# Two AdaLN/FFN layers on one core: no backward sum in the recurrence, a new order of gates, exponentials and row tiles, and unit products ahead of the first layer

## The chip, the cores and the metric

The kernel runs on one core of a Trainium2 chip. Its engines work side by side and wait for each other by semaphores: TensorE (matrix products and transposes; PE in the profile), VectorE (DVE), ScalarE (ACT), GpSimd (POOL), and SyncE (SP), which here only starts transfers. The metric is the time of one launch on the device, in microseconds (us), as the median of several runs.

## The reference

The input `x` is (2, 1024, 256), that is 2048 tokens of 256 channels. Two layers follow, each a conditioner and a feed-forward part, with residual sums around them:

```python
x = x + L0_ffn(L0_cond(x, cond, weight), W_in, b_in, W_out, b_out)
x = x + L1_ffn(L1_cond(x, cond, W_f, b_f, W_i, b_i, W_h, b_h), gate_weight, shared..., experts...)
```

`L0_cond` is a modulated product with a 256 x 256 matrix. `L0_ffn` is a quantized 256-1024-256 network with Gelu: its input and its hidden layer are rounded to 16 bits by the maximum over the whole tensor, so that nothing of the second product can start before the last Gelu's maximum is known. `L1_cond` is a gated recurrence along the sequence, written with cumulative sums:

```python
forget, inp = sigmoid(x W_f + b_f), sigmoid(x W_i + b_i)
gate_sum = forget + inp + EPS
log_ret = log(forget / gate_sum + EPS);  L = cumsum(log_ret)          # along the sequence
new_info = inp / gate_sum * (x W_h + b_h)
hidden = cumsum(exp(L[last] - L[t - 1]) * new_info) + exp(L) * initial_hidden
```

`L1_ffn` is a mixture of experts: a shared SwiGLU expert (inner width 938) for all tokens, and 8 routed experts of which each token takes 2, chosen by a softmax over `hidden @ gate_weight`.

## The kernel before

The order of each engine's work is written out by hand, and every wait is a semaphore wait in that order; an engine that waits holds all that is queued behind it.

**First layer.** Channels lie on the 128 partitions (DC = 2 chunks), tokens along the free dimension in NB = 4 blocks of 512. TensorE forms the conditioner's output, ScalarE drains it into `x0` (L598), VectorE and GpSimd take its maximum. TensorE transposes the first weights (L1329) and ScalarE drains these (L603). After the scale `gsc` is known, ScalarE rounds the four blocks of `x0` (L608), VectorE splits each into two float16 halves (L878, L879), and TensorE runs 32 groups of four products of 512 columns (L1344). ScalarE applies Gelu to each group (L613, Gelu table loaded ahead of the first), and VectorE takes the maximum of each (L916). When all are in, a second round of scales follows and the second product (L1356).

**Recurrence.** Eight units of work `n` = 0 to 7 (`rec_at`), four for each batch of 1024 tokens: for each, TensorE makes three gate products (L1379, into banks 0 to 2 or 3 to 5 of PSUM by the parity of `n`) and transposes two row tiles of the first layer's output (L1387), which ScalarE drains (`gates(n)`, L634 to L636, with the sigmoid table; `drain_x1r(n)`, L643) and SyncE stores. VectorE adds the gates (`add_gates`, L1009 and L1010) and multiplies (`times_gate`, L1017). For each batch and each chunk of channels ScalarE takes two logarithms (`logs`, L649 and L650), VectorE a forward scan into `hT` (`run_logs`, L1023) and a backward scan with a subtraction into `fgate` (`run_logs_back`, L1031 and L1032), ScalarE the two exponentials (`exp_first`, L656; `exp_back`, L662), VectorE product, scan and sum (`sum_terms`, L1042 to L1044), which gives the hidden rows (`hid_ready`). Sigmoid, logarithm, exponential, Gelu and Silu each come with a load of ScalarE's table when the kind changes. One unit of the shared expert's weights is split in between (`weight_high(SHARED_SLOT, 0, (7,))`, `low_halves`).

**Row tiles.** 16 tiles of 128 tokens. TensorE turns four at a time (`turn_rows`, L1364), ScalarE drains them (`drain_rows`, L681), VectorE scales them and splits them into halves (`make_rows`, L1051 to L1066). The first four are turned after the eighth unit of the recurrence, the others in the loop over the shared expert's tiles, at `ROWS = {2: 4, 5: 8, 7: 12}`.

**Shared expert.** A loop over k = 0 to 15, one tile each: TensorE makes gate and up products (L1421, 24 of 469 columns), turns the next tile's input (`turn_x`, L1412), does the down product of tile k - 2 (L1444) and turns the hidden layer of tile k - 1 (`turn_h`, L1455). ScalarE applies Silu (L720), drains the next input (`drain_x`, L666), sums (`sum_h`, L725), drains the result (L730) and the hidden layer (`high_h`, L734), and normalizes (L738). VectorE multiplies (`times_up`, L1187), makes scales (`h_scales`, L1191 to L1196) and the low half (`low_h`, L1210). Within it the second batch's recurrence is finished: scans at `SCANS = (0, 1)`, exponentials at `EXPS = 2`, terms at `TERMS = (3, 4)`, logits (L1395) after k = 0 and at `LOGITS = 5`, then choosing, weighing and placing at k = 6, 8 and 9. When the place of each row is known (L1170), GpSimd sends the rows to their experts' places in 32 scatters (L572), and the 39 routed tiles follow.

## Time and profile before

| | |
|---|---|
| median of 3 runs | 679.11 us (678.61 to 681.8) |
| the profiled execution's own time | 680.38 us |
| its span in the profile | 678.6 us |
| TensorE busy | 608.5 us, 90% |
| VectorE busy | 469.1 us, 69% |
| ScalarE busy | 466.3 us, 69% |
| GpSimd busy | 162.2 us, 24% |
| mean granted clock of TensorE | 0.962 of full |

The time is that of the whole launch; the span runs from the first to the last record of the profile and is a little shorter. Busy shares are means over stages that have different limits. The granted clock has two levels, 1.0 (2.4 GHz) and 0.5 (1.2 GHz); a number in between is a mean over a stretch. In a timeline, an instruction's start, its duration, its engine and line, what it writes and reads, and in brackets the engine's idle time before it and who ended that; equal instructions in a row are merged, with their count.

### The profile page before, as it was taken

To read this page: it belongs to the slowest core of one execution; us is meant where nothing else is said; L and a number is where in the kernel's file an instruction comes from. 1 tells how busy PE (TensorE), PEld (TensorE's weight loads), DVE (VectorE), ACT (ScalarE), POOL (GpSimd) and SP (SyncE) were. 2 spreads that over 40 slices of the span, in tenths; PEclk is the share of its full clock that TensorE was granted. 3 is DMA by queue.
4 is the path that set the end of the run, shared out by engine and by line. 5 is a ranking of instruction groups with operands and counts; after the bars stand their busy time and mean duration, and the time that the engine had idled before them with its cause. 6 is when DMAs were issued, how large, how long until landed. Compare 5 with 4: busy or idle time off the path is not lost.

```text
span 678.6 us, 12477 instructions
## 1 busy us (share of the span) xinstructions
PE 608.5 (90%) x3728; PEld 378.4 (56%) x3729; DVE 469.1 (69%) x961; ACT 466.3 (69%) x680; POOL 162.2 (24%) x192
## 2 busy tenths in 40 slices
PE   5696989976988999886995999999999999999984
PEld 2342334434645666544653666666666666666653
DVE  1898998799857568776855767768677686733330
ACT  1688964977494564567847778687787877866661
POOL 2060000000022212766233222222222222222222
PEclk9899899988989899998997999999999999999997
DMA  8990005010002811345844443112221221121112
GB/s 287 375 314 0 1 0 206 32 46 17 1 8 55 324 13 21 107 82 145 315 93 118 121 154 85 31 31 31 31 31 32 34 36 31 31 32 16 17 16 23
DMA packets 26448, 56.74 MB, mean 84 GB/s; under 512 B 3344, under 2 KB 22672, under 8 KB 25008
## 3 DMA queue, kind: packets, MB, share of 16 engines
q1 hardware_dynamic: 16896, 44.74, 19.4%
q0 software_dynamic: 9520, 11.61, 11.1%
q8 instruction: 17, 0.28, 0.2%
q14 instruction: 15, 0.12, 0.1%
HBM read 37.44 MB, written 18.89 MB: 83 GB/s over the span
## 4 chain that ended last, share of the span: by engine, by line
PE 60%; DVE 15%; ACT 8%; issue 7%; POOL 5%; DMA 5%; POOLq 0%; SPq 0%; DVEq 0%; ACTq 0%
PE ps L1421 28%; PE ps L1444 14%; PE ps L1455 5%; POOL moved_rows L572 4%; PE ps L1344 4%; PE ps L1318 2%; PE ps L1379 2%; DMA out_rows<-yb,idx 2%; DVE weight_slots L944 2%; ACT h_T L734 1%; DVE work L1187 1%; DVE weight_slots L1043 1%; DVE weight_slots L940 1%; PE ps L1412 1%; DVE h_T L1210 1%
## 5 line engine op out<-in xcount | busy, mean ns | idle before, releaser
L1421 PE MATMUL ps<-weight_slots,xT 128*128 (+1 forms) x1320 | 279.6, 368 | 4.6 <-ACT weight_slots L681 3.0
L1421 PEld LDWEIGHTS ps<-weight_slots,xT 128*128 128x128 f16 x1320 | 130.0, 99 | 135.1 <-issue 8.7
L552 POOL DMA_INDIRECT out_rows<-yb,idx x55 | 87.3, 1586 | 355.6 <-ACT yb L730 288.4
L1444 PE MATMUL ps<-weight_slots,h_T 128*128 (+1 forms) x1155 | 140.0, 278 | 18.7 <-DVE h_T L1213 18.7
L1444 PEld LDWEIGHTS ps<-weight_slots,h_T 128*128 128x128 f16 x1155 | 112.1, 99 | 35.6 <-issue 14.9
L1187 DVE TENSOR_TENSOR work<-work,ps 128x938 f32<-128x938 f32 x55 | 62.2, 1131 | 61.9 <-PE ps L1421 52.7
L1210 DVE TENSOR_TENSOR h_T<-ps,h_T 128x896 f16<-128x896 f32 x55 | 59.9, 1089 | 54.9 <-ACT h_T L734 54.7
L725 ACT ACTIVATE work<-work 128x938 f32<-128x938 f32 x55 | 54.1, 984 | 53.8 <-DVE work L1187 53.8
L673 ACT ACTIVATE weight_slots<-weight_slots,wscale (+1 forms) x64 | 56.8, 893 | 21.0 <-DVE wscale L904 16.3
L666 ACT ACTIVATE xT<-ps 128x512 f16<-128x512 f16 x55 | 32.8, 596 | 52.8 <-PE ps L1412 52.7
L720 ACT ACTIVATE work<-ps,gup_inv 128x938 f32<-128x938 f32 x55 | 57.0, 1037 | 10.3 <-PE ps L1421 10.2
L547 POOL COPY idx<-dst 128x1 int32 (+1 forms) x55 | 49.1, 893 | 48.7 <-DMA out_rows<-work 48.7
L738 ACT ACTIVATE hn<-work,h_inv 128x938 f32<-128x938 f32 x55 | 59.1, 1074 | 2.1 <-DVE h_inv L1194 2.1
L734 ACT ACTIVATE h_T<-ps 128x1024 f16<-128x1024 f32 x55 | 56.1, 1020 | 5.9 <-PE ps L1455 5.8
L884 DVE TENSOR_REDUCE part_max<-weight_slots 128x1 f32 (+2 forms) x36 | 59.1, 1659 | 0.7 <-issue 0.3
L963 DVE SCALAR_TENSOR_TENSOR weight_slots<-weight_slots,wscale (+2 forms) x56 | 55.8, 1002 | 3.0 <-ACT weight_slots L673 1.1
L1455 PE MATMUL ps<-ident,hn 128*128 128x128 f32 x440 | 57.0, 273 | 0.0
L1455 PEld LDWEIGHTS ps<-ident,hn 128*128 128x128 f32 x440 | 49.7, 141 | 0.6
L1379 PE MATMUL ps<-weight_slots 128*128 128x512 f32 x96 | 43.7, 605 | 0.0
L1356 PE MATMUL ps<-weight_slots 128*128 128x512 f16 x128 | 31.1, 402 | 9.2 <-DVE weight_slots L944 9.2
L730 ACT ACTIVATE yb<-ps,y_scale 128x256 f32<-128x256 f32 x55 | 25.4, 462 | 15.6 <-issue 6.6
L572 POOL DMA_INDIRECT moved_rows<-weight_slots,slot_of x32 | 32.0, 1000 | 14.4 <-issue 9.1
(202 smaller groups left out, 654.0 us busy)
## 6 DMA issues: line engine op xcount, KB each, us to landing
weight_slots<-in_experts SPq DMA_DIRECT2D x9, 2900.0 KB, 10.7
moved_rows<-weight_slots SPq DMA_DIRECT2D x1, 5070.0 KB, 29.1
xin<-moved_rows SPq DMA_DIRECT2D x39, 130.0 KB, 2.1
weight_slots<-in_x_t SPq DMA_DIRECT2D x4, 512.0 KB, 7.3
out_rows<-work SPq DMA_DIRECT2D x16, 128.0 KB, 1.8
weight_slots<-in_w_in_t SPq DMA_DIRECT2D x1, 1024.0 KB, 10.3
weight_slots<-in_w_out SPq DMA_DIRECT2D x1, 1024.0 KB, 10.9
out_rows<-yb,idx POOLq DMA_INDIRECT x55, 3.8
```

The costliest lines, as they stand in the source:

```text
L552: G.indirect_dma_start(out, bass.IndirectOffsetOnAxis(ap=idx[:, u:u + 1], axis=0), yb[:, u, :], None, compute_op=ALU.add).then_inc(added, 16)
L572: G.indirect_dma_start(moved, bass.IndirectOffsetOnAxis(ap=slot_of[:, choice, t:t + 1], axis=0), rows[:, t, :], None).then_inc(sent, 16)
L720: A(silu, gate_ps, ACT.Silu, scale=gup_inv[:, bass.ds(k, 1)]).then_inc(silu_ready, 1)
L734: A(h_T[:, 0].rearrange("p c t -> p (c t)"), ps[:, 4 * BANK:6 * BANK], ACT.Copy).then_inc(hT_high, 1)
L738: A(hn[:, 0:I], h, ACT.Copy, scale=h_inv[:, 2:3])
L884: V.tensor_reduce(part_max[:, down, half:half + 1], pairs[:, :, I:PAIR] if down else pairs[:, :, 0:I], AX.XY, ALU.max, apply_absolute_valu ...
L1187: V.tensor_tensor(h.rearrange("p (b n) -> p b n", b=2), silu, up_ps, ALU.mult).then_inc(h_ready, 1)
L1210: V.tensor_tensor(h_T[:, 1, 0:IC - 1].rearrange("p c t -> p (c t)"), ps[:, 4 * BANK:4 * BANK + n], h_T[:, 0, 0:IC - 1].rearrange("p c t -> ...
L1379: ins = M(bank(a + g), recw[:, g, c, o * P:(o + 1) * P], x1[:, c, b * BLK:(b + 1) * BLK], start=(c == 0), stop=(c == DC - 1))
L1421: ins = M(bank(2 * which + b, 0, HALF), xT[:, part, c, :], Wh[:, bass.ds(at + (a + low * I + b * HALF), HALF)], start=(c == 0 and part == ...
L1444: M(bank(6, 0, D), h_T[:, part, c, :], Wh[:, bass.ds(at + (a + low * DU), D)], start=(c == 0 and part == 0 and low == 0), stop=False)
L1455: ins = nc.tensor.transpose(bank(4, c * P, P), hn[:, c * P:(c + 1) * P], ident[:])
```

## The change

- The backward scan is gone. `run_logs_back` copies the first column and adds the forward sums, shifted by one, to the logarithms of the gate sum; the exponential then takes scale -1 and the last forward sum as its bias. So `exp_back` now comes before `exp_first`, which overwrites these sums, and the two have separate semaphores.
- `sum_terms` is cut in two: the product, and the scan with the sum (`add_terms`). In the loop the product is placed ahead of the scales of tiles 3 and 4.
- ScalarE's order for batch 0: the fifth block's gates (`gates(4)`) ahead of all exponentials, the weight unit behind them; row tiles in two pairs; the logarithms of batch 1 in two places; `gates(7)` behind the first tile's input.
- TensorE turns the first two row tiles ahead of the eighth unit of the recurrence, the next two within tile 0; ahead of them it does 12 products of the unit matrix with itself, whose result nobody reads.
- 22 such products stand ahead of the first layer's products, and a Gelu of one column ahead of the rounding.
- At k = 5 the hidden layer of tile 4 is turned and drained ahead of the row tiles; `make_rows` writes the scales behind the row halves.

```diff
+        def row_at(t):
+
+            return (6 + t, D) if t < 2 else (4 if t < 4 else t // 2 % 2, t % 2 * D)
...
+            A(dinv[:, 0, 0:1], dinv[:, 0, 0:1], ACT.Gelu)
             act.wait_ge(gsc_ready, 1)
...
             def exp_first(batch, c):
-                act.wait_ge(logs_run, batch * DC + c + 1)
+                act.wait_ge(back_ready, batch * DC + c + 1)
                 A(hT[:, c, t], hT[:, c, t], ACT.Exp).then_inc(exps_ready, 1)
...
-                A(fgate[:, c, t], fgate[:, c, t], ACT.Exp).then_inc(exps_ready, 1)
+                A(fgate[:, c, t], fgate[:, c, t], ACT.Exp, bias=hT[:, c, (batch + 1) * SEQ - 1:(batch + 1) * SEQ],
+                  scale=-1.0).then_inc(back_ready, 1)
...
-            exp_first(0, 0)
-            weight_high(SHARED_SLOT, 0, (7,))
             gates(4)
             drain_x1r(4)
-            exp_back(0, 0)
-            exp_first(0, 1)
-            exp_back(0, 1)
-            for n in (5, 6):
-                gates(n)
-                drain_x1r(n)
-            drain_rows(0)
-            gates(7)
+            for c in range(DC):
+                exp_back(0, c)
+            for c in range(DC):
+                exp_first(0, c)
+            weight_high(SHARED_SLOT, 0, (7,))
+            gates(5)
+            drain_x1r(5)
+            drain_x1r(6)
+            drain_rows(0, 2)
+            gates(6)
+            logs(1, 0)
             drain_x1r(7)
             drain_x(0)
-            for c in range(DC):
-                logs(1, c)
+            gates(7)
+            drain_rows(2, 2)
+            logs(1, 1)
...
+                if k == LOGITS:
+                    high_h(k - 1)
                 if k in ROWS:
                     drain_rows(ROWS[k])
-                if k >= 1:
+                if k >= 1 and k != LOGITS:
                     high_h(k - 1)
...
-                back = fgate[:, c, t][:, ::-1]
-                then(V.tensor_tensor_scan(back, back, gsum_whole(batch, c)[:, ::-1], 0.0, ALU.add, ALU.subtract))
-                V.tensor_tensor(fgate[:, c, t], fgate[:, c, t], gsum_whole(batch, c), ALU.subtract)\
-                    .then_inc(info_ready, 1)
+                log_sum = gsum_whole(batch, c)
+                past = hT[:, c, batch * SEQ:(batch + 1) * SEQ - 1]
+                V.tensor_copy(fgate[:, c, t][:, 0:1], log_sum[:, 0:1])
+                V.tensor_tensor(fgate[:, c, t][:, 1:SEQ], past, log_sum[:, 1:SEQ], ALU.add).then_inc(info_ready, 1)
...
-                dve.wait_ge(exps_ready, 2 * m + 2)
+                dve.wait_ge(back_ready, m + 1)
                 i = cand[:, c, t]
-                then(V.tensor_tensor(i, i, fgate[:, c, t], ALU.mult))
+                V.tensor_tensor(i, i, fgate[:, c, t], ALU.mult).then_inc(terms_ready, 1)
+
+            def add_terms(batch, c):
+
+                t = slice(batch * SEQ, (batch + 1) * SEQ)
+                m = batch * DC + c
+                i = cand[:, c, t]
+                dve.wait_ge(terms_ready, m + 1)
                 then(V.tensor_tensor_scan(fgate[:, c, t], i, i, 0.0, ALU.add, ALU.bypass))
+                dve.wait_ge(exps_ready, m + 1)
...
-            low_halves(SHARED_SLOT, 0, (7,))
-            sum_terms(0, 0)
-            sum_terms(0, 1)
+            for c in range(DC):
+                sum_terms(0, c)
+                add_terms(0, c)
+            add_gates(4)
+            add_gates(5)
             dve.wait_ge(consts, 12)
...
-            for n in (4, 5):
-                add_gates(n)
+            low_halves(SHARED_SLOT, 0, (7,))
             make_rows(0, 2)
             for n in (6, 7):
                 add_gates(n)
-            make_rows(2, 2)
             for n in (4, 5, 6, 7):
                 times_gate(n)
+            make_rows(2, 2)
...
+                if k in TERMS:
+                    sum_terms(1, TERMS.index(k))
...
                 if k in TERMS:
-                    sum_terms(1, TERMS.index(k))
+                    add_terms(1, TERMS.index(k))
...
+            pe.wait_ge(x0_ready, 5)
+            pe.wait_ge(consts, 12)
+            for _ in range(22):
+                M(bank(4), ident_h[:], ident_h[:].unsqueeze(1).to_broadcast([P, 4, P]), start=True, stop=True)
             pe.wait_ge(win_ready, 4)
...
+                if n == NB * DC - 1:
+                    pe.wait_ge(rows_raw, 2)
...
-            for n in range(NB * DC):
+            for n in range(NB * DC - 1):
                 recurrence(n)
+            pe.wait_ge(gates_done, NB * DC - 2)
+            keep_warm(3, 12)
+            pe.wait_ge(hid_ready, DC)
+            pe.wait_ge(x1r_ready, T - 2)
+            turn_rows(0, 2)
+            recurrence(NB * DC - 1)
             pe.wait_ge(gates_done, NB * DC - 1)
-            pe.wait_ge(hid_ready, DC)
-            turn_rows(0)
-            pe.wait_ge(gates_done, NB * DC)
             pe.wait_ge(x1r_ready, T)
...
                 gate(k, shared, k == 0)
+                if k == 0:
+                    pe.wait_ge(gates_done, NB * DC)
+                    turn_rows(2, 2)
                 up(k, shared, k == 0)
...
+                if k == LOGITS:
+                    turn_h(k - 1)
                 if k in ROWS:
                     pe.wait_ge(silu_ready, k + 1)
                     pe.wait_ge(hid_ready, DC if ROWS[k] < T // 2 else BATCH * DC)
                     turn_rows(ROWS[k])
-                if k >= 1:
+                if k >= 1 and k != LOGITS:
                     turn_h(k - 1, k == 1)
```

## Rows read from the trace of the kernel before

**Rows 1.** The page's slices: TensorE's granted clock in tenths, 17 us each.
```profile
PEclk9899899988989899998997999999999999999997
```

**Rows 2.** Short stretches: times, length, busy time of five engines, PEclk, DMA share, GB/s.
```profile
29.50:30.00 0.50, 0.00 (x0) 0.00 (x0) 0.00 (x0) 0.50 (x1) 0.00 (x0) 0.50 1.09 335
...
36.00:36.50 0.50, 0.50 (x3) 0.16 (x2) 0.50 (x2) 0.50 (x2) 0.50 (x1) 0.75 1.09 335
...
142.00:142.50 0.50, 0.50 (x2) 0.19 (x1) 0.50 (x3) 0.50 (x2) 0.00 (x0) 0.94 0.00 0
```

**Rows 3.** Timelines of the first layer: TensorE, ScalarE, VectorE.
```profile
24.67 1.91 PE L1329 MATMUL ps<-ident,weight_slots 128*128 128x128 f32 x16
32.43 29.66 PE L1344 MATMUL ps<-weight_slots 128*128 128x512 f16 x128 [5.84 <-issue]
...
29.10 4.63 ACT L608 ACTIVATE weight_slots<-weight_slots,big,sc 128x1024 f32<-128x1024 f32 x4 [1.59 <-DVE gsc L873]
34.37 1.28 ACT L613 ACT_TABLE_LOAD   x1 [0.64 <-PE ps L1344]
35.67 27.23 ACT L613 ACTIVATE weight_slots<-ps,bia,gsc 128x512 f32<-128x512 f32 x32
...
42.52 15.06 DVE L916 TENSOR_REDUCE small<-weight_slots 128x1 f32<-128x512 f32 x25
...
62.94 0.69 DVE L916 TENSOR_REDUCE small<-weight_slots 128x1 f32<-128x512 f32 x1 [0.18 <-ACT weight_slots L613]
```

**Rows 4.** Timeline of VectorE in the recurrence of batch 0.
```profile
132.81 2.29 DVE L1031 TENSOR_TENSOR_SCAN weight_slots<-weight_slots 128x1024 f32<-128x1024 f32 x1
135.14 1.23 DVE L1032 TENSOR_TENSOR weight_slots<-weight_slots 128x1024 f32<-128x1024 f32 x1
...
148.16 1.22 DVE L1042 TENSOR_TENSOR weight_slots<-weight_slots 128x1024 f32<-128x1024 f32 x1
149.41 2.29 DVE L1043 TENSOR_TENSOR_SCAN weight_slots<-weight_slots 128x1024 f32<-128x1024 f32 x1
151.74 1.28 DVE L1044 SCALAR_TENSOR_TENSOR weight_slots<-weight_slots,cond 128x1024 f32<-128x1024 f32 x1
```

**Rows 5.** Timeline of ScalarE in the recurrence and up to the first Silu.
```profile
132.37 1.28 ACT L656 ACT_TABLE_LOAD   x1
...
135.35 1.28 ACT L634 ACT_TABLE_LOAD   x1
...
139.05 1.28 ACT L662 ACT_TABLE_LOAD   x1
...
158.92 0.60 ACT L666 ACTIVATE xT<-ps 128x512 f16<-128x512 f16 x1 [1.60 <-PE ps L1412]
...
166.04 1.04 ACT L720 ACTIVATE work<-ps,gup_inv 128x938 f32<-128x938 f32 x1
```

**Rows 6.** Timeline of TensorE in the recurrence and in tiles 0 and 1.
```profile
138.91 1.09 PE L1387 MATMUL ps<-ident,weight_slots 128*128 128x128 f32 x4 [3.43 <-ACT work L643]
...
147.34 5.32 PE L1379 MATMUL ps<-weight_slots 128*128 128x512 f32 x12
...
166.08 3.93 PE L1395 MATMUL ps<-gatew,weight_slots 128*128 128x8 f32 x32
169.86 6.38 PE L1421 MATMUL ps<-weight_slots,xT 128*128 128x469 f16 x24
```

**Rows 7.** Timeline of VectorE, tiles 2 to 5: multiplications and the idle behind tile 3's.
```profile
184.86 1.12 DVE L1187 TENSOR_TENSOR work<-work,ps 128x938 f32<-128x938 f32 x1
...
198.35 1.13 DVE L1187 TENSOR_TENSOR work<-work,ps 128x938 f32<-128x938 f32 x1 [2.71 <-issue]
200.62 0.15 DVE L1191 TENSOR_SCALAR h_inv<-h_inv 128x1 f32<-128x1 f32 x1 [1.14 <-ACT work L725]
...
217.53 1.12 DVE L1187 TENSOR_TENSOR work<-work,ps 128x938 f32<-128x938 f32 x1
```

**Rows 8.** Timeline of GpSimd: the first scatter of rows.
```profile
269.73 1.00 POOL L572 DMA_INDIRECT moved_rows<-weight_slots,slot_of  x1 [4.94 <-DVE weight_slots L1170]
```

More of the change, by code:

```diff
@@ L335, in adaln_ffn_moe @@
         exps_ready = sem("exps_ready")
+        back_ready = sem("back_ready")
+        terms_ready = sem("terms_ready")
         hid_ready = sem("hid_ready")
@@ L673, in weight_high, with drain_rows @@
                     A(hi, src, ACT.Copy, scale=scale_of(v)[:, n % 2:n % 2 + 1]).then_inc(high_done, 1)
-            def drain_rows(t0):
-                for t in range(t0, t0 + 4):
+            def drain_rows(t0, n=4):
+                for t in range(t0, t0 + n):
                     act.wait_ge(rowt_done, t - t % 2 + 2)
@@ L680, in drain_rows @@
                         act.wait_ge(rows_ready, t - 3)
-                    A(hrow[:, t % 4, :], bank(t // 2 % 2, t % 2 * D, D), ACT.Copy).then_inc(rows_raw, 1)
+                    A(hrow[:, t % 4, :], bank(*row_at(t), D), ACT.Copy).then_inc(rows_raw, 1)
             gates(0)
@@ L775, in _ @@
                     for c in range(DC):
+                        exp_back(1, c)
+                    for c in range(DC):
                         exp_first(1, c)
-                        exp_back(1, c)
                 if k == CHOOSE:
@@ L1067, in make_rows @@
                                            halves[:, 0:D], ALU.mult, ALU.subtract).then_inc(rows_ready, 1)
+                V.tensor_scalar(gup_inv[:, t0:t0 + n], rstat[:, 1, 0:n], winv[:, 0, 0:1], None, ALU.mult)\
+                    .then_inc(meta_ready, n)
+                V.tensor_copy(r[:, :, INV:INV + 1], rstat[:, 1, 0:n].unsqueeze(2))
+                V.memset(r[:, :, ROW - 1:ROW], 0.0)
+                V.tensor_copy(r[:, :, DST:DST + 1].bitcast(I32), rowid[:, t0:t0 + n].unsqueeze(2))
             def keep_logits(half):
@@ L1090, in _ @@
                 run_logs_back(0, c)
-            low_halves(SHARED_SLOT, 0, (7,))
-            sum_terms(0, 0)
-            sum_terms(0, 1)
+            for c in range(DC):
+                sum_terms(0, c)
+                add_terms(0, c)
+            add_gates(4)
+            add_gates(5)
             dve.wait_ge(consts, 12)
@@ L1359, in _, with turn_rows @@
                             ins.then_inc(mm2_done, 1)
-            def turn_rows(t0):
-                for t in range(t0, t0 + 4):
+            def turn_rows(t0, n=4):
+                for t in range(t0, t0 + n):
+                    where, col = row_at(t)
                     for c in range(DC):
-                        ins = nc.tensor.transpose(bank(t // 2 % 2, (t % 2 * DC + c) * P, P),
+                        ins = nc.tensor.transpose(bank(where, col + c * P, P),
                                                   hT[:, c, t * P:(t + 1) * P], ident[:])
@@ L1397, in logits, with keep_warm @@
                 ins.then_inc(logits_done, 1)
-            for n in range(NB * DC):
+            def keep_warm(where, times):
+                for _ in range(times):
+                    M(bank(where), ident_h[:], ident_h[:].unsqueeze(1).to_broadcast([P, 4, P]), start=True, stop=True)
+            for n in range(NB * DC - 1):
                 recurrence(n)
+            pe.wait_ge(gates_done, NB * DC - 2)
[4 more added lines that the diff above has]
+            recurrence(NB * DC - 1)
             pe.wait_ge(gates_done, NB * DC - 1)
-            pe.wait_ge(hid_ready, DC)
-            turn_rows(0)
-            pe.wait_ge(gates_done, NB * DC)
             pe.wait_ge(x1r_ready, T)
```

5 lines of the change are left out of this document (removed).

## Prediction

> **What bounds the kernel now.** I read the page's slices first: TensorE's granted clock is full in most of them, and the slices under 9 lie in the first half, around the places where TensorE waits [rows 1]. Fine stretches around those places came second. The clock is at 1.2 GHz (0.50) from 29.5 us, some 3 us after TensorE stopped, and comes back in the slice that begins at 36.0, four microseconds after work resumed; the same happens around 139 to 142 [rows 2]. Third came the engines' timelines of the first layer [rows 3], of the recurrence [rows 4 to 6] and of the shared expert's tiles [rows 7], in order of time, to find the engine that ends last in each stretch. Last, GpSimd: its first scatter of rows waits for VectorE's routing result [rows 8]. From there on (32 scatters, the landing, the routed tiles) I found no releaser that does not itself hang on the scatters, on the loads issued with them or on TensorE's stream. So the question of this case is one: how much earlier does the first scatter start? All that is won before it should reach the end once, no more.
>
> The sum is made against the profiled execution, 680.38 us by its own time (span 678.6). That is 1.27 over the median of 679.11, so the forecast for a median is 1.27 under the sum.
>
> **Part 1, the first layer: 22 products and an early Gelu table.** TensorE's transposes end at 24.67 + 1.91 = 26.58; its first product starts at 32.43, when VectorE has split the first block [rows 3]. With 3.8 us of it at half clock, 128 products took 29.66; at full clock they would take about 29.66 - 1.9 = 27.8, or 0.217 each. The 22 new ones run from 26.58 with the clock still full and end at 26.58 + 22 x 0.217 = 31.4, ahead of 32.43: hidden behind ScalarE's and VectorE's rounding. At half clock they would end at 26.58 + 22 x 0.434 = 36.1, 3.7 late. The first group of four then ends at 32.43 + 0.87 = 33.3, not 34.1. ScalarE ends its rounding at 29.10 + 4.63 = 33.73. Before, it then waited to 34.37, loaded the table (1.28) and started Gelu at 35.67. Now the load sits in the idle 1.59 ahead of 29.10: 27.51 + 1.28 and an activation of one element (I take 0.2; from 0 to 0.7, a Gelu of 512 elements being 0.85) make 29.0, just in time. Gelu starts at about 33.85, 1.8 earlier, and its 32 calls (27.23) end at 61.1. VectorE's maxima follow: 25 took 15.06 back to back from 42.52, 0.602 each, so by their own pace the last can't start before 42.52 + 31 x 0.602 = 61.2; before, it started at 62.94. Value: -1.7, between -1.75 and 0 (if the load doesn't fit). Everything up to the recurrence starts by this step, so it carries over whole.
>
> On the load the trace and a page differ. The load takes 1.28 and the next activation starts 0.02 behind it (34.37 + 1.28 = 35.65, Gelu at 35.67 [rows 3]). The Trainium skill, "ScalarE: Activation LUTs", section "What ACT_TABLE_LOAD costs", adds a drain of about 1.38 us to every switch, which speaks against this change: the early load would then push the rounding 1.3 late and leave some 0.4 of the gain, and the extra switch of Part 3 would cost 1.4 more; the sum would be -4.5 in place of -7.2. I go by the rows.
>
> **Part 2, no backward sum.** In times of the profile before (Part 1 is added at the end). Per batch and half of the channels a scan of 2.29 and a subtraction of 1.23 [rows 4] become a copy of one column (0.1, an estimate from the scans' neighbours; 0.2 at most) and an addition of the same size. That is -2.2 on VectorE, four times. For batch 0: the scan is done by 132.81, addition to 134.15, second scan to 136.43, addition to 137.8. ScalarE, free at 132.37, now first loads Sigmoid and drains the fifth block's gates and rows (load 1.28 plus 2.42, by the distance from 135.35 to 139.05 [rows 5]) until 136.07, loads Exp to 137.35, and does four exponentials at 0.95: the first ready at 138.4, all at 141.2. VectorE multiplies (1.23) from 138.45, scans (2.29), adds (1.28), twice: 138.45 + 9.6 = 148.05. Before, batch 0 was done at 151.74 + 1.28 = 153.02 [rows 4]. So the first hidden rows exist 5.0 earlier.
>
> **Part 3, order of TensorE and ScalarE.** The seventh block's products can start after ScalarE's rows at 136.07 and end at 141.9. TensorE then waits for the rows drained behind gates(5), which end at 141.2 + 0.65 (last weight unit) + 1.28 + 1.73 + about 0.4 = 145.3: an idle of 3.4 us, like the one that ended at 138.91 (3.43) and was followed by half clock until 142.0 to 142.5 [rows 2, 6]. I take the clock as low from about 145.2 to 148.6. The 12 keep-warm products start at 146.2: 6 at half clock, 6 at full, ending near 150.05, two microseconds after the hidden rows are ready. Without that cold stretch they would end at 148.8. Two row tiles are turned to 150.5, and the last block (12 products, 5.32 at full clock [rows 6] less the tail of the last, 5.15) ends at 155.65. ScalarE drains the rows at 150.7 to 151.3, gates(6) to 153.0, loads Ln, does one pair of logarithms to 156.2, drains the last rows to 156.9; TensorE turns tile 0; its drain starts at 157.4, where it was 158.92 [rows 5]. Then ScalarE has more to do than before: Sigmoid load, gates(7) (to 161.1), two row tiles (to 162.5), Ln load and the second pair (to 165.85), Silu load: the first Silu at 167.1, against 166.04 [rows 5]. One switch of table more than before, 1.28, and the five microseconds of Part 2 are gone at this point, with 1.1 lost.
>
> TensorE, meanwhile, has done the first tile's products and the first logits by 168.1 (before: 166.08 to 169.86 [rows 6]), so that tile 1 starts at 168.8, when its input is drained, not 169.86. Its 24 products meet the half clock that follows the narrow logit products (6.38 for them in the rows); with the low stretch beginning some 2 us earlier, as the logits do, they take about 6.2 and end at 175.0, not 176.24. So VectorE's multiplication of tile 1 is some 1.1 earlier than before. There the second batch's backward scan falls out of VectorE's full queue, -2.2, so tile 2's multiplication moves from 184.86 to 181.5 [rows 7]. Tile 3's, behind ScalarE's exponentials, moves from 198.35 to 195.3 (-3.0). For tiles 3 and 4 the multiplication by the exponentials goes into VectorE's idle 1.14 ahead of the sums [rows 7]; a round shrinks from (217.53 - 198.35) / 2 = 9.59 by 1.25 to 8.34. So tile 5's multiplication is at 195.3 + 2 x 8.34 = 212.0, 5.5 before 217.53. It sets the hidden rows of batch 1, the second logits and so the routing: the first scatter moves by as much, 269.73 to 264.2 [rows 8]. Row scales written behind the row halves save 0.3 where tile inputs wait, inside these numbers. SP's two expert loads hang on the same hidden rows and move along; they end long before the scatters.
>
> **Sum.** -1.7 - 5.5 = -7.2: 680.38 - 7.2 = 673.2 for a run like the profiled one, and 679.11 - 7.2 = 671.9 for the median. Bounds: if the clock stays up at 145 the rows come 1.8 earlier and the sum is -9 (670.1); if two more low stretches of 3.4 us arise in tiles 0 to 6 (each 1.7 lost; before there were such ones at 169, and their places will shift), it is -3.8 (675.3); if the Gelu load doesn't fit, -5.5.
>
> **Rivals.**
> (a) The half clock holds through the last block: the other 6 keep-warm products and the 12 of the block at half clock, 1.3 and 5.2 us more, hence tile 0 and first Silu up to 6.5 us later than I have them. For it: the idle ahead. Against: 142.0 to 142.5, back within 3.5 us of work [rows 2, 6]. Time: 671.9 + 6.5 = 678.4 at most; with 1 us of it absorbed 677.4, within 0.5%.
> (b) The gain is won on TensorE and VectorE but lost in ScalarE's queue: first Silu at 167.1 or later holds tiles 1 and 2, since each of ScalarE's drains is queued behind it. Then only Part 1, one back scan and the two shorter rounds stay: -1.7 - 2.2 - 2.5 + 1.1 = -5.3, 673.8.
> (c) Slower. ScalarE's drain of two row tiles now stands ahead of gates(6), the last rows, tile 0 and everything to the first Silu. Each microsecond that TensorE turns them late is paid in full by that chain. It has 7.2 us to eat before the change loses, 10.6 before it is slower by over 0.5%; by rows the lateness is 2.0, with (a) some 8.5. With a wait of 12 us there the time would be 684. Nothing I find makes 12.
> (d) No effect: something behind the scatters binds, such as the experts' loads. Against it: the scatter's releaser is VectorE [rows 8]. Time 679 less at most 1.7.
>
> **Chances.** Forecast 0.55, its range 669.5 to 675; (b) 0.22; (a) 0.12; (d) 0.06; (c) 0.05. A measurement tells about 0.5% (3.4 us) from no change: faster is under 675.7. That is the forecast, (b), and a little of (a): 0.82; same 0.13; slower 0.05. The range for eight in ten reaches from 669 to 676.
>
> **What would show it.** Gelu's first call at about 33.9 with granted clock 1.00 there; the second hidden sum of batch 0 done near 146.4 (148.05 - 1.7); a table load between the last gates and each pair of logarithms; first Silu near 165.4; tile 5's multiplication near 210.3; first scatter near 262.5, and from it to the end the same time as before. Wrong would be: the 22 products past 32.4, a clock of 0.50 under the last block, or a first scatter that moved by less than 4.

## The result, and the profile after

The changed kernel takes 676.12 us (median of 8 runs, 675.72 to 678.26), the kernel before 680.31 (8 runs): ratio 0.995, 95% interval 0.9933 to 0.9968. That ratio is a gain of 3.4 us; the two medians are 4.2 apart. The forecast was a gain of 7.2 and a median of 671.9, in a range of 669.5 to 675. Its median stood on 679.11 for the kernel before, which here is 680.31, so 1.2 us of what 676.12 lies above 671.9 is that starting point and not the change. The profiled execution after took 677.67 (span 675.9), 2.7 less than the one before.

Two executions don't start alike: the end of the first weights' transposes, 26.58 before, is 27.30 after, while nothing that comes earlier was changed. So I count from that point in this table; "again" is a second profile of the same changed kernel, from the experiments (its transposes end at 25.92).

| us from the end of the weight transposes | before | forecast | after | after, again |
|---|---|---|---|---|
| first Gelu | 9.09 | 7.3 | 7.05 | 7.17 |
| hidden rows of batch 0 done | 126.44 | 119.8 | 119.78 | 119.90 |
| first Silu | 139.46 | 138.8 | 140.20 | 139.22 |
| multiplication of tile 1 | 149.69 | 146.9 | 149.21 | 147.49 |
| multiplication of tile 5 | 190.95 | 183.7 | 186.24 | 184.52 |
| multiplication of tile 6 | 203.92 | 196.7 | 200.83 | 199.12 |
| first scatter | 243.15 | 236.0 | 239.96 | 238.27 |
| first scatter to the end of the span | 408.9 | 408.9 | 408.6 | 409.4 |

Up to the hidden rows of batch 0 the forecast holds within 0.3. Then 4 us of it go, in three places: ahead of the first Silu, at tile 1 and at tile 6. What stands behind the first scatter moves as a block here, as forecast.

The slices of the changed kernel, which answer to [rows 1]: of the first 22 slices 6 are under 9, where it was 8.

```profile
PEclk9999899979899899997997999999999999999997
```

The timelines of the first layer, TensorE, ScalarE and VectorE, for [rows 3]:

```profile
27.14 4.91 PE L1360 MATMUL ps<-ident_h 128*128 128x512 f16 x22
33.14 27.79 PE L1372 MATMUL ps<-weight_slots 128*128 128x512 f16 x128 [1.09 <-issue]
...
28.25 1.28 ACT L610 ACT_TABLE_LOAD   x1
29.54 0.20 ACT L610 ACTIVATE dinv<-dinv 128x1 f32<-128x1 f32 x1
29.81 4.64 ACT L615 ACTIVATE weight_slots<-weight_slots,big,sc 128x1024 f32<-128x1024 f32 x4
34.35 27.39 ACT L620 ACTIVATE weight_slots<-ps,bia,gsc 128x512 f32<-128x512 f32 x32
...
43.23 19.23 DVE L929 TENSOR_REDUCE small<-weight_slots 128x1 f32<-128x512 f32 x32
```

The 22 products take 4.91, all at full clock, and end 1.1 ahead of the first real one (27.14 + 4.91 against 33.14); 128 products take 27.79 in place of 29.66. The load sits in the idle of ScalarE, with no gap left, and VectorE's 32 maxima run back to back: it is now VectorE that sets the end of this stage.

The recurrence: VectorE's copy, addition and last sum of batch 0, TensorE's transposes, unit products, row tiles and last block, ScalarE's drain of the row tiles, its first tile input and first Silu, for [rows 4 to 6]:

```profile
131.63 0.15 DVE L1045 COPY weight_slots<-weight_slots 128x1 f32<-128x1 f32 x1
131.70 1.22 DVE L1046 TENSOR_TENSOR weight_slots<-weight_slots 128x1023 f32<-128x1023 f32 x1
...
145.80 1.28 DVE L1065 SCALAR_TENSOR_TENSOR weight_slots<-weight_slots,cond 128x1024 f32<-128x1024 f32 x1
...
144.44 1.09 PE L1418 MATMUL ps<-ident,weight_slots 128*128 128x128 f32 x4 [3.92 <-ACT work L650]
145.33 5.15 PE L1433 MATMUL ps<-ident_h 128*128 128x512 f16 x12
150.31 0.60 PE L1393 MATMUL ps<-ident,weight_slots 128*128 128x128 f32 x4
150.75 5.32 PE L1408 MATMUL ps<-weight_slots 128*128 128x512 f32 x12
...
150.95 0.66 ACT L689 ACTIVATE weight_slots<-ps 128x256 f32<-128x256 f32 x2 [4.99 <-PE ps L1393]
...
157.72 0.60 ACT L674 ACTIVATE xT<-ps 128x512 f16<-128x512 f16 x1 [0.52 <-PE ps L1451]
...
167.50 1.04 ACT L730 ACTIVATE work<-ps,gup_inv 128x938 f32<-128x938 f32 x1
```

The hidden rows are there at 145.80 + 1.28 = 147.08; TensorE turns the first of them at 150.31. In between it is busy with unit products, all 12 at 0.43, half clock. The short stretches of the same kernel show it (columns as in [rows 2]); between the recurrence and the scatter there are three low stretches, 143.3 to 150.2, 167.2 to 174.1 and 218.4 to 225.3:

```profile
143.50:144.00 0.50, 0.00 (x0) 0.00 (x0) 0.50 (x1) 0.50 (x2) 0.00 (x0) 0.50 0.00 0
149.50:150.00 0.50, 0.50 (x2) 0.15 (x1) 0.50 (x4) 0.00 (x0) 0.00 (x0) 0.50 0.00 0
167.50:168.00 0.50, 0.50 (x4) 0.50 (x4) 0.50 (x3) 0.49 (x1) 0.00 (x0) 0.50 0.00 0
173.50:174.00 0.50, 0.50 (x3) 0.17 (x2) 0.04 (x1) 0.16 (x1) 0.00 (x0) 0.50 0.00 0
218.50:219.00 0.50, 0.50 (x4) 0.50 (x4) 0.50 (x1) 0.50 (x2) 0.23 (x2) 0.50 1.30 557
224.50:225.00 0.50, 0.50 (x3) 0.26 (x2) 0.00 (x0) 0.00 (x0) 0.00 (x0) 0.50 0.00 0
```

TensorE in tiles 0, 1, 5 and 6 (logits and gate and up products), VectorE's multiplications of tiles 2, 3, 5 and 6, and the first scatter, for [rows 6 to 8]:

```profile
164.64 4.57 PE L1426 MATMUL ps<-gatew,weight_slots 128*128 128x8 f32 x32
169.09 7.39 PE L1460 MATMUL ps<-weight_slots,xT 128*128 128x469 f16 x24
...
216.19 4.98 PE L1426 MATMUL ps<-gatew,weight_slots 128*128 128x8 f32 x32 [1.20 <-ACT yb L740]
221.02 7.02 PE L1460 MATMUL ps<-weight_slots,xT 128*128 128x469 f16 x24
...
182.84 1.13 DVE L1209 TENSOR_TENSOR work<-work,ps 128x938 f32<-128x938 f32 x1
...
196.88 1.13 DVE L1209 TENSOR_TENSOR work<-work,ps 128x938 f32<-128x938 f32 x1 [2.95 <-issue]
...
213.54 1.12 DVE L1209 TENSOR_TENSOR work<-work,ps 128x938 f32<-128x938 f32 x1
...
228.13 1.13 DVE L1209 TENSOR_TENSOR work<-work,ps 128x938 f32<-128x938 f32 x1 [4.86 <-PE ps L1460]
...
267.26 1.01 POOL L578 DMA_INDIRECT moved_rows<-weight_slots,slot_of  x1 [4.93 <-DVE weight_slots L1192]
```

In the kernel before, the second logits and tile 6's products stood so:

```profile
220.18 3.74 PE L1395 MATMUL ps<-gatew,weight_slots 128*128 128x8 f32 x32 [0.48 <-ACT yb L730]
223.78 6.63 PE L1421 MATMUL ps<-weight_slots,xT 128*128 128x469 f16 x24
```

Logits that took 3.74 to 3.93 take 4.57 and 4.98, and the 24 products behind them 7.39 and 7.02, against 4.97 at full clock elsewhere in this profile. Tiles 3 to 5 run at 8.33 a round (forecast 8.34). But from tile 5's multiplication to the scatter it is 53.7, where it was 52.2.

### The profile page after: what moved, and what is told of

The parts are those of the page before. It is cut to its first block, busy times and chain, and to the rows that moved or that the text cites. A ratio compares the mean times of both kernels' runs of the same rounds, so it can differ in the third digit from the quotient of the medians.

```text
span 675.9 us, 12547 instructions
## 1 busy us (share of the span) xinstructions
PE 616.6 (91%) x3762; PEld 383.2 (57%) x3763; DVE 459.0 (68%) x961; ACT 468.6 (69%) x682; POOL 164.3 (24%) x192
## 4 chain that ended last, share of the span: by engine, by line
PE 64%; DVE 12%; ACT 8%; issue 6%; POOL 5%; DMA 4%; POOLq 0%; SPq 0%; DVEq 0%; ACTq 0%
PE ps L1460 28%; PE ps L1483 15%; PE ps L1494 5%; POOL moved_rows L578 4%; PE ps L1372 4%; PE ps L1408 3%; PE ps L1342 3%; DMA out_rows<-yb,idx 2%; DVE weight_slots L957 2%; ACT h_T L744 1%; PE ps L1451 1%; PE ps L1426 1%; DVE weight_slots L953 1%; DVE work L1209 1%; DVE h_T L1232 1%
## 5 line engine op out<-in xcount | busy, mean ns | idle before, releaser
L553 POOL COPY idx<-dst 128x1 int32 (+1 forms) x55 | 51.2, 930 | 49.9 <-DMA out_rows<-work 49.9
```

## The experiments

Two theories. **Clock**: what is missing was lost to half clock, in the wait behind the seventh unit and behind the logits. **Queue**: it was lost in ScalarE's order, as rival (b) has it, and the clock is beside the point. All times are ratios to the kernel before on the same chip, with 95% intervals; counts are from the end of the weight transposes, each from one profile.

| run | ratio | first Silu | tile 5 to tile 6 | first scatter |
|---|---|---|---|---|
| before | 1 | 139.5 | 13.0 | 243.2 |
| changed | 0.995 (0.9933 to 0.9968) | 140.2 | 14.6 | 240.0 |
| changed, again | 0.9929 (0.9901 to 0.9957) | 139.2 | 14.6 | 238.3 |
| Part 1 alone | 0.9982 (0.995 to 1.0014) | 137.8 | 13.9 | 243.0 |
| early Gelu table alone | 0.9988 (0.9963 to 1.0012) | 139.9 | 13.0 | 243.6 |
| no backward sum, alone | 1.0019 (1.0007 to 1.0032) | 140.7 | 14.6 | 245.3 |
| changed, no 12 products | 0.9918 (0.9883 to 0.9952) | 139.5 | 14.6 | 238.5 |
| changed, wait filled | 0.9897 (0.9869 to 0.9925) | 137.1 | 14.6 | 236.2 |
| the same, logits in portions | 0.9893 (0.9877 to 0.9908) | 137.1 | 11.3 | 236.9 |
| changed, logits filled | 0.9867 (0.984 to 0.9895) | 139.1 | 12.3 | 234.4 |
| both filled | 0.9843 (0.9827 to 0.986) | 137.1 | 12.3 | 232.4 |
| both filled, no Part 1 | 0.9899 (0.9867 to 0.9932) | 138.6 | 12.3 | 233.9 |
| before, logits filled | 0.9983 (0.9966 to 1.0) | 139.3 | 13.3 | 242.6 |

**Part 1 alone**, on the kernel before:

```diff
+            A(dinv[:, 0, 0:1], dinv[:, 0, 0:1], ACT.Gelu)
             act.wait_ge(gsc_ready, 1)
...
+            pe.wait_ge(x0_ready, 5)
+            pe.wait_ge(consts, 12)
+            for _ in range(22):
+                M(bank(4), ident_h[:], ident_h[:].unsqueeze(1).to_broadcast([P, 4, P]), start=True, stop=True)
             pe.wait_ge(win_ready, 4)
```

> The kernel before with the 22 unit products and the early Gelu column alone. The changed kernel's profile shows the first Gelu 2.0 us earlier counted from the end of the weight transposes, and the second product of the first layer 1.9 earlier. If this part carries through to the end, the time is 1.7 to 1.9 us (0.26%) under before. Rival: low-clock stretches later fall elsewhere in the shifted timeline and take part of it back; then the gain in the profile at the recurrence is 1.9, but less or more than that at the first scatter, by up to 1.7 each way.

Gelu came at 7.06, 2.0 earlier, and the hidden rows of batch 0 at 124.57, 1.9 earlier. At the first Silu 1.7 was left, at tile 5's multiplication 1.0, at the scatter 0.1. The time can't be told from before. So the step does all that was forecast of it where it stands, and in this profile the stretches behind take it back: the row tiles at 216.10 and the 8 products behind them ran at half clock, which they did not before, so that from these row tiles to the second logits it was 3.39 in place of 2.42.

**The early table alone**, the first of the two edits above:

> The kernel before with the early Gelu column alone, no unit products. The first layer's products then start at half clock again, so the first group ends 0.9 later than in the changed kernel. If the table load is what held Gelu, the first Gelu starts about 1.2 to 1.4 earlier than in before (34.3 in its times) and ScalarE then waits for products at half clock for one or two groups: 0.9 to 1.3 us gained. If the clock is what counted, next to nothing is gained (0 to 0.4).

First Gelu at 34.76 - 26.96 = 7.8, so 1.3 earlier, then idles of 0.87 and 0.51 on ScalarE, waiting for products at half clock:

```profile
29.47 4.64 ACT L609 ACTIVATE weight_slots<-weight_slots,big,sc 128x1024 f32<-128x1024 f32 x4
34.76 0.78 ACT L614 ACTIVATE weight_slots<-ps,bia,gsc 128x512 f32<-128x512 f32 x1 [0.65 <-PE ps L1345]
36.40 0.78 ACT L614 ACTIVATE weight_slots<-ps,bia,gsc 128x512 f32<-128x512 f32 x1 [0.87 <-PE ps L1345]
37.70 25.82 ACT L614 ACTIVATE weight_slots<-ps,bia,gsc 128x512 f32<-128x512 f32 x30 [0.51 <-PE ps L1345]
```

The table load is most of Part 1 at the first call, and the products are what lets the following calls keep pace: without them the last Gelu ended at 37.70 + 25.82 - 26.96 = 36.6 by the count, where it was 36.3 before. So of the 0.9 to 1.3 us that I had expected nothing reaches the end of the stage, and in the time there is nothing that can be told from none.

**Without the 12 unit products** of the changed kernel:

```diff
-            keep_warm(3, 12)
```

> The changed kernel without the 12 unit products ahead of the first row tiles. They took 5.15 us, all at half clock, and ended 3.2 after the hidden rows of batch 0 were there. Theory: they cost more than they save, because the clock comes back at a set time after the work resumes: row tiles are turned at about 147.2, the last block ends near 154.5 instead of 155.9, the first Silu is 1.4 earlier and the time 0 to 1.5 us under the changed kernel. Rival: they are what brings the clock back; without them the last block runs at half clock all through, ends near 157.5, and the time is 1 to 2 us over the changed kernel.

The row tiles were turned as soon as the rows were there, 119.9 in place of 123.0. But the last block behind them ran at half clock for nearly half of its products, 7.47 in place of 5.32, and ended at 128.3 by the count, where I had reckoned 127.2:

```profile
145.84 1.09 PE L1393 MATMUL ps<-ident,weight_slots 128*128 128x128 f32 x4 [2.11 <-DVE weight_slots L1065]
146.72 7.47 PE L1408 MATMUL ps<-weight_slots 128*128 128x512 f32 x12
```

First Silu 0.7 earlier than in the changed kernel's first profile, 0.3 later than in its second; the intervals of the times overlap. The 12 products don't pay for themselves visibly, and they don't cost much either: they run at half clock while real work waits, and without them the clock came back on the real work.

**The wait filled.** All eight banks of PSUM hold something undrained in that wait, so the fill repeats real products (the same values are written again):

```diff
-                for g in range(3):
+                for g in (0, 1, 0, 1, 2) if n == NB * DC - 2 else range(3):
...
-            keep_warm(3, 12)
+            keep_warm(3, 10)
```

> The changed kernel, with two of the three gate products of the seventh unit done twice (the second time with the same result) in TensorE's idle 3.9 us behind it, and 10 unit products in place of 12. Theory, the clock was lost in that wait: with it filled, the granted clock stays 1.0 to 147, the unit products take 2.2 us, the rows are turned by 147.5 instead of 150.3, the first Silu is at 164.5 instead of 167.5 (3 us earlier), and the time is 1 to 3 us under the changed kernel. Rival, ScalarE's queue sets the first Silu by itself: rows are turned 3 us earlier but the first Silu moves by less than 1, and the time by less than 0.5.

The clock stayed at 1.0: ten unit products in 2.32 (0.21 each after the first), rows turned 0.06 after they were there.

```profile
144.71 2.32 PE L1433 MATMUL ps<-ident_h 128*128 128x512 f16 x10
146.94 0.66 PE L1393 MATMUL ps<-ident,weight_slots 128*128 128x128 f32 x4
147.43 5.32 PE L1408 MATMUL ps<-weight_slots 128*128 128x512 f32 x12
```

First Silu at 137.1, 3.1 (against the second profile 2.1) earlier, as the clock theory has it; the queue theory allowed less than 1. ScalarE's queue and its extra table loads are unchanged: from its drain of the row tiles to the first Silu it is 164.20 - 147.63 = 16.6, and in the changed kernel 167.50 - 150.95 = 16.6. So whatever TensorE is late with the row tiles is passed on whole by ScalarE, and the lateness itself was the clock's. The scatter is at 236.2. In the time the step is less sure: 0.9897 lies clear of the first measurement of the changed kernel (0.9933 to 0.9968) by its upper end of 0.9925, but its interval overlaps that of the second.

**The logits filled**, in the changed kernel. The added wait in the second half is for the bank that the unit products write:

```diff
             def logits(half):
 
                 where, col = LOGITS_AT
+                free = 2 if half else 5
+                if half:
+                    pe.wait_ge(h_ready, LOGITS + 1)
                 for t in range(half * T // 2, (half + 1) * T // 2):
+                    M(bank(free), ident_h[:], ident_h[:].unsqueeze(1).to_broadcast([P, 4, P]), start=True, stop=True)
```

> The changed kernel with one unit product of 512 columns ahead of the products of each row tile's logits (8 in each of the two logits stretches). In the changed kernel the first logits took 4.57 us and tile 1's gate and up products behind them 7.39, the second 5.0 and tile 6's 7.0, against about 3.7 and 5.0 at full clock. Theory: the narrow logit products are what the clock falls behind; with wide ones between them it stays at 1.0. Each stretch pays 1.7 us for the added products and wins 0.8 to 1.3 + 2.0 to 2.4: tiles 1 and 6 end 1.2 to 1.6 earlier each, of which the second reaches the first scatter (0.5 to 2.5 us under the changed kernel). Rival: the clock falls there for another reason (the waits before); then each stretch is 1.7 to 3.4 longer and the time 1.7 to 3 us over the changed kernel.

Both runs of 24 products behind the logits came back to full clock:

```profile
166.86 4.96 PE L1464 MATMUL ps<-weight_slots,xT 128*128 128x469 f16 x24
...
211.59 0.39 PE L1428 MATMUL ps<-ident_h 128*128 128x512 f16 x1 [1.20 <-ACT yb L740]
...
216.21 4.96 PE L1464 MATMUL ps<-weight_slots,xT 128*128 128x469 f16 x24
```

The scatter moved to 234.4, 3.9 to 5.6 ahead of the two profiles of the changed kernel, more than the 0.5 to 2.5 that I had expected, although 16 products were added. The interval (0.984 to 0.9895) lies clear of both of the changed kernel. The second logits begin behind the same idle of 1.20 as in the changed kernel, and the clock stays full all the same: that idle alone is not what lowers it.

**The logits in portions** of four row tiles, with the wait filled; `logits` now counts quarters, and VectorE's copies of the logits move one tile later with them:

```diff
-                if k == 0:
-                    logits(0)
+                if k < 2:
+                    logits(k)
+                if k == LOGITS + 1:
+                    logits(3)
...
-                    logits(1)
+                    logits(2)
```

> The fill of the wait, and the logits of each batch in two portions of four row tiles, the second one tile later (tiles 0 and 1, tiles 5 and 6), with their copies on VectorE moved along; nothing added. Theory: stretches of narrow products of 1.9 us instead of 3.7 leave the clock up, so that tile 1 and tile 6 run at full clock; tile 6's multiplication comes 12 to 12.8 us behind tile 5's instead of 14.6, the first scatter at 233.5 to 235 from the end of the weight transposes (236.2 with the fill of the wait alone). Rival: the clock falls in any case, at another place, and the scatter stays at 236 or comes up to 1 later by the waits that the portions add.

A miss for the idea that shorter stretches of narrow products do. Half clock stood there all the same:

```profile
164.83 6.64 PE L1461 MATMUL ps<-weight_slots,xT 128*128 128x469 f16 x24 [2.54 <-ACT xT L674]
...
214.98 6.64 PE L1461 MATMUL ps<-weight_slots,xT 128*128 128x469 f16 x24
```

Behind the first portion TensorE was now idle for 2.54, waiting for tile 1's input, and behind the row tiles of tile 5 for 1.20 as before. The low stretches were 3.4 long here, the second from 216.2, 1.3 behind the end of the narrow products. The fill in the other version differs: it stands between the narrow products, and in the first logits also in time in which TensorE would have waited for tile 1's input. Tile 6's multiplication came 11.3 behind tile 5's, and the portion moved into tile 6 gave that back (scatter 0.7 later than with the wait filled alone).

**Both filled**: the two edits above together.

> The fill of the wait (seventh unit's products done twice) and the fill of the logits together. With the first alone the first scatter was at 236.2 us from the end of the weight transposes, against 240.0 in the changed kernel. Theory (clock): a further 1 to 2 us, scatter at 234.5 to 235.5 by that count, tile 6 within 13.2 us of tile 5 instead of 14.6. Rival: no further gain, or a loss of up to 2.

Scatter at 232.4, better than the 234.5 to 235.5 expected. From the recurrence to the scatter no low stretch is left. At 670.24 us (ratio 0.9843) it has the lowest ratio here, clear of both kernels; its interval overlaps that of the logits filled alone. Not all of the 10.8 us at the scatter reach the end of this profile: from the scatter on it took 411.5, where it was 408.9 before. One low stretch there is 10.2 long (349.4 to 359.6) in place of 6.8 (360.5 to 367.3). Over all the profiles this last part took 407.9 to 411.5.

```profile
258.47 1.00 POOL L578 DMA_INDIRECT moved_rows<-weight_slots,slot_of  x1 [4.93 <-DVE weight_slots L1192]
```

**No backward sum, alone**, on the kernel before:

```diff
-                A(fgate[:, c, t], fgate[:, c, t], ACT.Exp).then_inc(exps_ready, 1)
+                A(fgate[:, c, t], fgate[:, c, t], ACT.Exp, bias=hT[:, c, (batch + 1) * SEQ - 1:(batch + 1) * SEQ],
+                  scale=-1.0).then_inc(back_ready, 1)
...
-            exp_first(0, 0)
+            exp_back(0, 0)
             weight_high(SHARED_SLOT, 0, (7,))
             gates(4)
             drain_x1r(4)
-            exp_back(0, 0)
-            exp_first(0, 1)
-            exp_back(0, 1)
+            exp_first(0, 0)
+            exp_back(0, 1)
+            exp_first(0, 1)
...
-                back = fgate[:, c, t][:, ::-1]
-                then(V.tensor_tensor_scan(back, back, gsum_whole(batch, c)[:, ::-1], 0.0, ALU.add, ALU.subtract))
-                V.tensor_tensor(fgate[:, c, t], fgate[:, c, t], gsum_whole(batch, c), ALU.subtract)\
-                    .then_inc(info_ready, 1)
+                log_sum = gsum_whole(batch, c)
+                past = hT[:, c, batch * SEQ:(batch + 1) * SEQ - 1]
+                V.tensor_copy(fgate[:, c, t][:, 0:1], log_sum[:, 0:1])
+                V.tensor_tensor(fgate[:, c, t][:, 1:SEQ], past, log_sum[:, 1:SEQ], ALU.add).then_inc(info_ready, 1)
```

> The kernel before with the backward sum removed and nothing else moved: each exponential pair only changes places (back first, then first). For batch 0 VectorE is free 4.4 us earlier, but ScalarE's order is unchanged: its first exponential now waits for VectorE's addition at 134.2 instead of going at 133.7, so that the hidden rows of batch 0 come at 153 to 155 (before 153.0): no gain, if the new order of the fifth gates is what freed them. For batch 1 the scan falls out of VectorE's queue: tile 2's multiplication 2.2 earlier or, with the first part's delay, 0.5 to 2.2. Time 0.5 to 2 us under before. Rival: the removal by itself gives the 5 us in batch 0 and the order adds nothing: hidden rows at 148 to 149.

The removal is worth nothing without the order; it was 0.2% slower than before. From VectorE's first forward scan to the hidden rows of batch 0 it took 153.24 - 132.00 = 21.2 us, against 153.02 - 130.49 = 22.5 in the kernel before and 147.08 - 129.30 = 17.8 in the changed one: 1.3 of the 4.7. VectorE stands idle for 3.48 where the scans were, waiting for ScalarE's exponentials:

```profile
143.59 1.23 DVE L1044 TENSOR_TENSOR weight_slots<-weight_slots 128x1024 f32<-128x1024 f32 x1 [3.48 <-ACT weight_slots L657]
```

The profile also shows longer low stretches in the first layer (28.6 to 38.8 and 66.1 to 76.4, against 29.4 to 36.2 and 67.0 to 73.8 before), which put the first scan 1.5 later by the count of the table; and the low stretch behind the second logits is 6.9 long (223.1 to 230.0) in place of 3.4, with tile 6 at 14.6 behind tile 5 as in the changed kernel. So the 0.2% are no clean price of the removal. I had expected 0.5 to 2 us gained.

**Logits filled in the kernel before:**

> The kernel before with the unit products among the logits alone (16 of 512 columns), nothing of the change. In the kernel before, low-clock stretches of about 3.4 us lay behind the first logits (from 169.4) and behind the second (from 224.0), and each cost about 1.7; the added products cost 1.7 each. Theory: the clock stays up behind both and gain and cost cancel: first scatter and time within 1.5 us of before (0.998 to 1.002). In the changed kernel the same fill gained 5.5, since the low stretches there were 6.8 long. Rival: the fill gains as much here (over 3 us), and then it has nothing to do with the change.

The scatter came 0.5 earlier, the time is 0.9983 (0.9966 to 1.0) of before: gain and cost cancel, as the theory has it. Tile 1's 24 products took 4.96 in place of 6.38, and its multiplication came 0.8 earlier. The fill pays with the change and hardly without it.

**Both filled, without Part 1:**

> The version with both fills, without the 22 unit products and the early Gelu column. Theory: with the clock held up from the recurrence on, the first layer's 1.9 us is carried whole to the first scatter, so that leaving it out costs 1.7 to 2.1 us there and in the time; alone on the kernel before it had gained 2.0 at Gelu and 0.1 at the scatter. Rival: it is lost between first layer and scatter here too, and the time is within 0.7 us of the version with both fills.

The scatter is 1.5 later than with Part 1, so with the clock held up 1.5 of its 1.9 arrives there. The ratio is 0.0056 higher, which would be 3.8 us; the interval is wide (0.9867 to 0.9932), and the two did not run side by side. The profile is of the fastest of its six executions (670.66, the others up to 677.46, with less granted clock). So 1.5 is what this one profile shows, and how much of Part 1 arrives in the time stays open between nothing that can be told and some 4 us.

**The changed kernel again:**

> The changed kernel once more, unaltered, on the same chip as the other runs of this call. Expected 0.993 to 0.997 of before. If the places of the low-clock stretches depend on where the work happens to stand when the chip decides, its profile shows them at other places or with other lengths than the first profile (143.3 to 150.2, 167.3 to 174.0, 218.0 to 225.3), and the first scatter differs by 1 to 3 us when counted from the end of the weight transposes (240.0 in the first). If they are fixed by the kernel's own work, all three are within 0.5 us of the first.

The low stretches lay at 144.0 to 147.4, 167.9 to 171.3 and 215.7 to 222.5: the first two half as long as in the first profile. The same 12 products ran in 4.44 in place of 5.15, and tile 1's in 6.64 in place of 7.39; only the third stretch was long in both.

```profile
143.66 4.44 PE L1433 MATMUL ps<-ident_h 128*128 128x512 f16 x12
...
213.09 4.63 PE L1426 MATMUL ps<-gatew,weight_slots 128*128 128x8 f32 x32 [1.20 <-ACT yb L740]
217.57 7.38 PE L1460 MATMUL ps<-weight_slots,xT 128*128 128x469 f16 x24
```

So 1.7 of the 4 us that the first profile lacks are the chance of that execution, which was 1.5 slower than its median, while this one was 1.1 faster than its own. The other 2.3 are there again.

## Why the prediction was wrong

**Part 1: right where it stands.** The load fits (34.35 is 2.0 earlier than before by the count), the products are hidden, the last maximum bounds the gain. 128 products at full clock take 27.79, forecast 27.8. The load costs 28.25 + 1.28 = 29.53 and the activation starts at 29.54: no drain shows. What the Trainium skill says in "ScalarE: Activation LUTs", section "What ACT_TABLE_LOAD costs", a drain of about 1.38 us with every switch of tables, is not in these rows: the activation ahead of the load ends at 26.18 + 2.05 = 28.23 and the one behind it starts at 29.54. The sum with it (-4.5), though nearer to the measured -3.4, would have been near for the wrong reason. What failed is "it carries over whole": alone, 0.1 of 2.0 was left at the scatter; with the clock held up, 1.5.

**Part 2: right in size.** Hidden rows of batch 0 at 119.8, as forecast; the rounds of tiles 3 and 4 at 8.33. The run with the removal alone shows that the removal needs ScalarE's new order, which the forecast had as one walk.

**Part 3: the step that failed,** in the price that it put on half clock. "I take the clock as low from about 145.2 to 148.6": in the first profile it was low from 143.3 to 150.2, so all 12 unit products ran at half clock and the rows were turned 1.2 later than reckoned. For tile 1's products, "they take about 6.2": 7.39. In the second profile the same two terms were off by 0.2 and 0.4 only. The third failed in both, and is the larger: "the first scatter moves by as much" as tile 5's multiplication. In the kernel before the clock fell as the second logits ended, at 224.0; in the changed one it fell inside them, at 218.4, and stayed low for 6.9 us instead of 3.4. From the start of the logits to what follows tile 6's products it is 11.7 (216.19 to 227.88) in place of 10.1 (220.18 to 230.24), so tile 6 came 1.6 later, on TensorE's own path, and that went to the scatter. The ledger of the first profile, by the table's count: -7.2 forecast; +1.4 at the first Silu, +0.9 more at tile 1, +0.2 to tile 5, +1.6 at tile 6 makes -3.1, measured -3.2. The last of the prediction's own signs of being wrong came true, "a first scatter that moved by less than 4".

The bounds had a case of this size, "if two more low stretches of 3.4 us arise in tiles 0 to 6", at -3.8. No more stretches arose: between the recurrence and the scatter there were five in the kernel before and three in the changed one, but these were 6.9 long in place of 3.4. That they can be so long was in the rows already: in the first layer of the kernel before, one lasted from 29.4 to 36.2, and [rows 2] shows its two ends. The case was a bound in the sum and had to be nearer to the centre: the trace of the kernel before has seven low stretches up to the scatter, none behind a rule that I could place to the microsecond, and I let three of them keep the length that one execution had given them.

**Rivals.** (a) was the nearest in kind, half clock behind the wait, but it does not last through the last block when the 12 products are there. (b), the loss in ScalarE's queue, falls with the wait filled: same queue, 2.1 to 3.1 less at the first Silu. (c) and (d) did not show. With the wait filled, scatter and time are where the forecast had them, 236.2 against 236.0 and 0.9897 against 671.9 / 679.11 = 0.9894, but that is luck in part, two misses that cancel: the first Silu came 1.7 earlier than forecast (137.1 against 138.8), since the forecast had left a low stretch in that wait, and tile 6 lost it again.

Not settled: why the third stretch is long. It is 6.8 to 6.9 long in all four profiles that have the whole change and the second logits in one piece without a fill (both of the changed kernel, the one without the 12 products, the one with the wait filled), and in the removal alone; it is 3.4 long in the kernel before and with the early table alone, and with Part 1 alone, where another of 3.4 lies ahead of it. That speaks for a cause in where the change puts the work, and against the chance of one execution; no run singles it out. The filled logits show that the idle of 1.2 ahead is not enough to lower the clock; whether the narrow products are enough without that idle, no run here separates. The portions say only that shorter narrow stretches with an idle beside them don't keep the clock up.

## What to carry to other kernels

Where the bound engine has two clock levels, a schedule that saves work elsewhere can be paid out in half clock: after the sum, walk the bound engine's own timeline again, mark each wait of some microseconds (here 3.9) and each stretch of narrow products, and price each at the longest low stretch seen (6.8 us in the kernel before, up to half of it lost), not at the one that the profile of before happened to give. A filler belongs in the wait itself, where the clock would fall, not behind it where real work is already waiting: 12 unit products behind the wait won nothing visible, filling wait and logits won 0.9 to 1.1% more. And take a second profile of the same kernel before trusting a difference of 2 us between two.

## What the runs showed of the hardware

- The same kernel's low-clock stretches differ between executions: 143.3 to 150.2 in one, 144.0 to 147.4 in the other, worth 0.7 us on the same 12 products, and 1.7 at the first scatter. The Trainium skill says the like in "TensorE: Matmul & The Clock Gate", section "What's actually happening": how many of a kernel's products run at the low clock changes from run to run. These two profiles agree: all of the 12 products at half clock in one, about 9 in the other (an estimate from their 4.44 us).
- The clock can fall while TensorE is at work, without an idle at that moment: in the changed kernel the clock fell at 167.2, inside 4.57 us of 32 products with 8 columns each; ahead of them it had stood idle for 0.80, 0.78 and 0.50 between 156.5 and 161.5. With a product of 512 columns ahead of every 4 of them it did not fall there, in the three versions of the changed kernel that had them and in the first logits of the kernel before.
- Unit products added in TensorE's idle time cost nothing that shows (22 in 4.91 us), and 16 in its busy time cost less than the half clock that they kept away: 16 x 0.213 = 3.4 us of products, 3.9 to 5.6 gained at the scatter.
